# A Fourier layer with group norm: weight loads on another queue, GpSimd's copies behind two normalisations, and a new order in the tiles of an image

### What does this kernel compute?

```python
x_ft = jnp.fft.rfft2(x, axes=(-2, -1))
top = jnp.einsum('bixy,ioxy->boxy', x_ft[:, :, :MX, :MY], w1)
bot = jnp.einsum('bixy,ioxy->boxy', x_ft[:, :, H - MX:, :MY], w2)
out_ft = jnp.zeros((B, C, H, W // 2 + 1), dtype=x_ft.dtype)
out_ft = out_ft.at[:, :, :MX, :MY].set(top)
out_ft = out_ft.at[:, :, H - MX:, :MY].set(bot)
x_spec = jnp.fft.irfft2(out_ft, s=(H, W), axes=(-2, -1))
x_loc = jnp.einsum('oi,bixy->boxy', conv_w, x) + conv_b[None, :, None, None]
h = jax.nn.gelu(x_spec + x_loc + x, approximate=False)
g = h.reshape(B, GROUPS, C // GROUPS, H, W)
mu = g.mean(axis=(2, 3, 4), keepdims=True)
var = g.var(axis=(2, 3, 4), keepdims=True)
g = (g - mu) / jnp.sqrt(var + EPS)
return g.reshape(B, C, H, W) * gn_w[None, :, None, None] + gn_b[None, :, None, None]
```

### What does the change do?

SyncE instead of ScalarE loads pieces 2 and 3 of the first weights, piece 2 behind the last tile of x. In the pixel stage the loads behind the stores of tiles 0 and 1 are issued one store sooner. GpSimd copies the high part of the first half of quarter 1 already at the end of the image before, and its low part only when the first two normalisations are done. TensorE makes the rows of a quarter behind the first pixels of a tile instead of ahead of them, except in tile 0; ScalarE writes the high parts of tiles after the second between the two halves of a tile, and VectorE subtracts, from tile 1 on, behind the first half's statistics.

```diff
@@ -372,6 +372,9 @@
                 sp.dma_start(ring[r], x_b[:, bass.ds(b, 1), t * TILE:(t + 1) * TILE]
                              .rearrange("p a n -> p (a n)")).then_inc(ring_in[r], 16)
 
+            load_weights(sp, 0, 2)
+            sp.wait_ge(a_sums, B * A_TILES // SLOTS_A * SLOTS_A)
+            load_weights(sp, 0, 3)
             sp.wait_ge(a_sums, B * A_TILES)
             load_weights(sp, 1, 0)
             sp.wait_ge(a_modes, B)
@@ -430,7 +433,9 @@
                     fetch_modes(sp, n + 2)
                 for t in range(TILES):
                     store(b, t)
-                    if t >= BEHIND:
+                    if 1 <= t <= BEHIND:
+                        next_load(b, t - 1)
+                    elif t > BEHIND + 1:
                         next_load(b, t - BEHIND)
                 for t in range(TILES - BEHIND, TILES):
                     next_load(b, t)
@@ -582,9 +587,12 @@
                 b = at_ring(image, 0)[0]
                 for t in range(TILES):
                     nxt = t // SL_TILES + 1
-                    if t % SL_TILES == 0 and not (last and nxt == SL):
+                    new_slice = t % SL_TILES == 0 and not (last and nxt == SL)
+                    if new_slice and t == 0:
                         kh_inverse(b + nxt // SL, nxt % SL)
                     pixels(image, 2 * t)
+                    if new_slice and t > 0:
+                        kh_inverse(b + nxt // SL, nxt % SL)
                     if t == 0 and not first:
                         pixels(image, 1, (0,))
                         group_mean(b - 1)
@@ -623,9 +631,8 @@
             for piece in range(PIECES):
                 for b in range((B - 1) * piece // PIECES, (B - 1) * (piece + 1) // PIECES):
                     keep_cols(b, range(SETS))
-                if piece == PIECES - 1:
-                    act.wait_ge(a_sums, B * A_TILES // SLOTS_A * SLOTS_A)
-                load_weights(act, 0, piece)
+                if piece < PIECES // 2:
+                    load_weights(act, 0, piece)
             act.wait_ge(a_sums, B * A_TILES)
             load_weights(act, 1, 1)
             act.wait_ge(a_modes, B)
@@ -665,9 +672,9 @@
                 for t in range(TILES):
                     r = at_ring(image, t)[1]
                     nxt = t // SL_TILES + 1
-                    if t % SL_TILES < JJ and not (last and nxt == SL):
-                        high_parts(b + nxt // SL, nxt % SL, t % SL_TILES)
                     for g in (2 * t, 2 * t + 1):
+                        if g % 2 == (t > 1) and t % SL_TILES < JJ and not (last and nxt == SL):
+                            high_parts(b + nxt // SL, nxt % SL, t % SL_TILES)
                         if not first and t + LEAD in ACT_NORMS:
                             norm(before(image), t + LEAD, g % 2)
                         act.wait_ge(pre, GROUPS_B * b + g + 1)
@@ -772,12 +779,13 @@
                     nc.vector.tensor_scalar(minus_shift, shift, -1.0, None, ALU.mult).then_inc(flipped, 1)
                 for t in range(TILES):
                     nxt = t // SL_TILES + 1
-                    if t % SL_TILES < JJ and not (last and nxt == SL) and (t > 0 or first):
-                        low_parts(b + nxt // SL, nxt % SL, t % SL_TILES)
                     if not first and t in DVE_NORM_AT:
                         norm(before(image), DVE_NORM_AT[t])
                     r = at_ring(image, t)[1]
                     for g in (2 * t, 2 * t + 1):
+                        if (g % 2 == (t > 0) and t % SL_TILES < JJ and not (last and nxt == SL)
+                                and (t > 0 or first)):
+                            low_parts(b + nxt // SL, nxt % SL, t % SL_TILES)
                         dve.wait_ge(gelu, GROUPS_B * b + g + 1)
                         for k in range(2):
                             o = g % 2 * GRP + k * BANK
@@ -847,12 +855,15 @@
                 pool.wait_ge(rstd_done, b + 1)
                 pool.sem_inc(pool_turn, 1)
 
-            def copies(b, sl, jj):
+            def copies(b, sl, jj, hi=True, lo=True):
                 n = JJ * (SL * b + sl) + jj
                 part = [rows[sl % 2][32 * i:32 * i + 32, :, 64 * jj:64 * jj + 64] for i in range(4)]
-                pool.wait_ge(high, QUAD * (n + 1))
-                pool.sem_inc(pool_turn, 1)
-                nc.gpsimd.tensor_copy(part[1], part[0].bitcast(F32)).then_inc(copied, 1)
+                if hi:
+                    pool.wait_ge(high, QUAD * (n + 1))
+                    pool.sem_inc(pool_turn, 1)
+                    nc.gpsimd.tensor_copy(part[1], part[0].bitcast(F32)).then_inc(copied, 1)
+                if not lo:
+                    return
                 pool.wait_ge(low, QUAD * (n + 1))
                 pool.wait_ge(copied, 2 * n + 1)
                 pool.sem_inc(pool_turn, 1)
@@ -863,12 +874,18 @@
             def image(b, last):
                 for sl in range(1, SL):
                     for jj in range(JJ):
-                        copies(b, sl, jj)
+                        if b > 0 and (sl, jj) == (1, 0):
+                            pool.wait_ge(normed, len(DVE_NORMS) * (b - 1) + LEAD)
+                            copies(b, sl, jj, hi=False)
+                        else:
+                            copies(b, sl, jj)
                         if (sl, jj) == (SL - 1, 0) and not last:
                             permute(b + 1)
                 if not last:
                     for jj in range(JJ):
                         copies(b + 1, 0, jj)
+                    copies(b + 1, 1, 0, lo=False)
+                    pool.wait_ge(copied, 2 * JJ * (SL * (b + 1) + 1) + 1)
                 root(b)
 
             pool.wait_ge(first_real, 1)
```

### Where does the old version spend its time?

The page is one execution under the profiler, slowest core; times in us unless marked ns, Lnnn a source line. Parts: engine busy times, 40 slices in busy tenths (PEclk is TensorE's granted clock), DMA queues, the critical chain, the costliest instruction groups (busy, mean ns, idle before and its releaser), DMA issues. The chain is left out here.

```text
span 2224.7 us, 30222 instructions
## 1 busy us (share of the span) xinstructions
PE 1888.0 (85%) x11844; PEld 1047.4 (47%) x11844; DVE 1608.3 (72%) x2218; ACT 1235.9 (56%) x1471; POOL 594.7 (27%) x306
## 2 busy tenths in 40 slices
PE   6878877887887598989999989889899999898990
PEld 2333433333335455555555555555555555555550
DVE  2433443343345479898998998998989989999883
ACT  0221121131133466777777767867777777777772
POOL 0000000000000243353434434434344344344420
PEclk9999999999999799999999999999999999999995
DMA  9999999999997925999999999999999999999897
GB/s 381 408 410 408 407 408 406 409 409 406 408 406 319 349 108 205 408 367 365 425 368 386 405 364 395 393 369 426 351 374 404 363 397 394 364 426 369 362 416 321
DMA packets 168877, 837.59 MB, mean 376 GB/s; under 512 B 15136, under 2 KB 36512, under 8 KB 102176
## 3 DMA queue, kind: packets, MB, share of 16 engines
q1 hardware_dynamic: 167296, 822.82, 93.0%
q10 hardware_dynamic: 1440, 12.85, 1.4%
HBM read 562.97 MB, written 272.63 MB: 376 GB/s over the span
## 5 line engine op out<-in xcount | busy, mean ns | idle before, releaser
L562 PE MATMUL ps_main<-head,mix 128*128 128x512 f32 x1664 | 873.3, 612 | 66.9 <-DMA head<-in_x 45.0
L575 PE MATMUL ps_main<-idft_w,row_modes 128*128 128x256 f32 x2048 | 793.1, 474 | 0.0
L575 PEld LDWEIGHTS ps_main<-idft_w,row_modes 128*128 128x128 f32 x2048 | 383.5, 192 | 470.9 <-issue 470.9
L784 DVE BATCH_NORM_STATS2 stats<-head 128x6 f32<-128x512 f32 x832 | 521.3, 681 | 89.5 <-ACT head L675 87.3
L675 ACT ACTIVATE head<-ps_main,params 128x1024 f32<-128x1024 f32 x416 | 459.6, 1112 | 211.2 <-PE ps_main L575 208.9
L855 POOL CAST row_modes<-row_modes 32x2048 fp32r<-32x2048 f32 x128 | 252.4, 1972 | 1095.9 <-ACT row_modes L651 1080.1
L760 DVE TENSOR_TENSOR row_modes<-ps_slice,row_modes 32x512 fp32r<-32x512 f32 x512 | 352.8, 689 | 26.9 <-ACT row_modes L651 9.3
L615 ACT COPY spec<-cols 32x512 f32<-32x512 f32 x62 | 66.6, 1075 | 546.0 <-DVE cols L721 544.8
L859 POOL CAST row_modes<-row_modes 32x2048 fp32r<-32x2048 f32 x128 | 285.8, 2233 | 247.4 <-DVE row_modes L760 235.8
L651 ACT CAST row_modes<-ps_slice 32x512 fp32r<-32x512 f32 x512 | 307.4, 600 | 78.0 <-PE ps_slice L534 68.6
L463 PE MATMUL ps_extra<-head,dft_h 64*64 64x512 f32 x2048 | 252.1, 620 | 81.3 <-DMA head<-in_x 75.6
(11 more groups left out here) (54 smaller groups left out, 876.2 us busy)
## 6 DMA issues: line engine op xcount, KB each, us to landing
head<-in_x SPq DMA_DIRECT2D x464, 1024.0 KB, 11.1
out<-head SPq DMA_DIRECT2D x208, 1024.0 KB, 12.7
tail<-in_x SPq DMA_DIRECT2D x48, 1024.0 KB, 12.2
out<-tail SPq DMA_DIRECT2D x48, 1024.0 KB, 12.3
head<-in_w ACTq DMA_DIRECT2D x6, 2048.0 KB, 11.3
modes<-mixed_modes SPq DMA_DIRECT2D x124, 64.0 KB, 6.1
head<-in_w SPq DMA_DIRECT2D x2, 2048.0 KB, 13.7
mixed_modes<-spec SPq DMA_DIRECT2D x3, 1024.0 KB, 5.4
```

The lines of the kernel that those rows point to most:

```text
L562: pe.matmul(ps_main[:, 2 * (g % 2) + k, :], mix[:], ring[r][:, o:o + BANK], start=True, stop=True, skip_group_check=True)
L575: mm = pe.matmul(bank[:, a * W:(a + 1) * W], rows[sl % 2][:, row, :], idft_w[:], start=False, stop=True, skip_group_check=True)
L784: nc.vector.bn_stats(stats[:, 2 * g + k, :], ring[r][:, o:o + BANK]).then_inc(bn, 1)
```

### What were the times without the change?

| what | value |
|---|---|
| median of 3 runs | 2234.17 us (2233.5 to 2236.03) |
| the profiled execution | 2226.46 us, span 2224.7 us |
| busy: TensorE, VectorE, ScalarE, GpSimd | 85%, 72%, 56%, 27% of the span |
| data moved | 837.59 MB, mean 376 GB/s |
| granted TensorE clock, mean | 0.962 of full |

### What did the forecast say?

It took loads of x to bound the first stage and each image's beginning to be the pixel stage's weak point. 2234 - 9 (weights) - 30 (15 beginnings) = 2195 us, with some loss to later copies 2200, range 2178 to 2226.

### Faster or slower?

New time over old: 0.9711, so faster.

The changed kernel takes 2170.33 us (2167.9 to 2172.58) against 2234.57 us: the ratio is 0.9711, 95% interval 0.9694 to 0.9728, so 64 us or 2.9% faster. The profiled executions differ by less, 2172.58 against 2226.46 us, since the one of before was 8 us under the median of its kernel.

A forecast was written before the change was run, and what follows sets the result against it.

The forecast's parts named there:

- The term of the weights: First stage: weight pieces 2 and 3 behind the last tile of x leave the stretch the loads fill, 9 us.
- The term of the pixel stage: Beginning of each image: normalisations and a load come sooner, 2 us gained at each of 15 beginnings, 30 us.
- the 4 us: Image's beginning: freed normalisations (1.5 us), tile 3's ahead of four subtractions, load one store sooner: some 4 us earlier in all.
- The halving: Pixel stage: later loads keep pace and transfers run nearly full, so half of some 4 us counts, 2 us an image.
- The wait of TensorE for tile 5's load: Image's beginning: the load tile 5 needs goes out late, at 1136.80, so TensorE stands still 3.40 us at 1145.08.
- The rival: Pixel stage: held-back copies and later subtractions bring tile 4's rows some 3 us later every image, 2270 us; slower chance 0.08.

### Why was the prediction right in its direction and too small in its size?

**The main cause.** Most of the 64 us is GpSimd standing aside. In the kernel before, three of its copies ran beside VectorE's work at every image's beginning and made it 4.6 us longer: the shift, a step on 128x1 elements that ends the statistics, took 1.72 us instead of 0.22, the first two normalisations 4.18 instead of 2.60, the third 2.85 instead of 1.33. The first stores of an image, and the loads behind them, wait for these steps, so the transfers run below their full 426 GB/s in the meantime; in the rest of the image they are full in both kernels (422 to 430 GB/s). An image moves 32 MB in loads and stores of 1024 KB and 8 x 64 KB of modes, 34.1 MB or 80 us at that rate; what it takes beyond was 8.5 us before and 5.6 us after. With the copies alone changed the kernel took 2184.89 instead of 2238.03 us, 53 us less; with them alone put back into the changed kernel, 2212.11 instead of 2170.33 us, 42 us more.

The Trainium skill, in "SBUF — State Buffer", section "Who interferes with whom", says that VectorE and GpSimd share one pair of ports, that an instruction of VectorE in a two-port mode or with two inputs from SBUF wants it, and that whoever comes second waits for the whole instruction of the other. This trace agrees: the shift ended 0.02 us behind the copy beside it, and a copy that started 0.10 us behind a normalisation took 2.99 us instead of 1.89.

**The term of the weights.** The prediction counted 9 us for taking two pieces of 2 MB out of the stretch that the loads of x fill. With the old queue put back the kernel took 2182.95 us, 12.6 us more, and adding the new queue to the changed copies took 2184.89 us to 2170.51, 14.4 us less (10.5 us when each is set against the kernel before that ran beside it, 2238.03 and 2234.13 us). The mechanism was right, the size 1.5 to 5 us too small.

**The term of the pixel stage was mis-sized, 2 us an image instead of 2.9, and laid mostly to the wrong step.** The prediction put together 1.5 us for two freed normalisations, four subtractions that no longer stand ahead of the normalisation of tile 3, and a load issued one store sooner, and took half of 4 us. Two parts of this failed. First, the normalisations: GpSimd's copies cost 4.6 us, not 1.5, because the shift and the third normalisation were held up too; the prediction read one of the three rows. Second, the loads and the order, to which it gave the rest of the 4 us, gave nothing beside the rest: with copies and weights alone changed, in the old order of loads and tiles, the kernel took 2170.51 us against 2170.33 for the whole change. The new order did bring the normalisation of tile 3 forward, to 12.4 us behind the aggregation of the statistics instead of 15.4 with the copies alone changed, but there it stood beside another copy and took 2.69 us instead of 1.35, and an image was no shorter for it. That the 4 us are near the 4.5 us by which the third normalisation ended sooner is luck, since most of them were put down to parts that gave nothing. The halving was the smaller error: for these 4.5 us an image became 2.9 us shorter, 64% of it.

**The wait of TensorE for tile 5's load** (3.40 us), by which the prediction told what the late load does, was not what an image paid. It went with the copies alone changed, and it went with everything but the copies changed. With the copies alone changed the load was issued 17 us behind the aggregation instead of 21.7, although it stood behind the store of tile 3 as before, since tile 3 was normalised sooner. With the copies put back and the load in its new place it was issued at 16.3 us, and the longest wait of an image fell from 3.2 to 1.7 us (medians of 14 images); yet an image took 88.2 us, hardly less than the 88.5 of before. What the transfers lose in that run they lose ahead of this wait: in the mean of 14 images they move 161 and 305 GB/s in the windows from 4 to 20 us behind the aggregation, and 425 to 427 in the next 24 us. Nor is TensorE free of the loads: in the image of the changed kernel that answers to the one with the 3.40 us, it waited four times for 0.26 to 1.33 us, 2.6 us together (0.44 to 1.40 us, 3.5 us together, with the copies alone changed). The transfers still set the pace. The clock differed too: in the 8 us around the long wait the granted clock was 0.79, a mix of 1.2 and 2.4 GHz after TensorE had stood still; in the windows of the changed kernel that answer to these it is 1.00, 2.4 GHz throughout.

**The rival,** that withheld copies would bring the rows of tile 4 some 3 us later, did not come. With the whole change TensorE waited 6.4 us in all for the low parts' copies in the 1240 us from 860 on, under 0.5 us an image.

**What stays open.** Putting only the loads back, in the new order within the tiles, cost 22 us (2192.8 us), while loads and order put back together cost nothing. So the new order wants the earlier loads. The trace shows one wait of TensorE of 3.2 us or more in each of 14 images of that run, the one looked at being for the first pixels of tile 4, ahead of which the old order has 2.0 us of row transform, and a granted clock of 0.53 in the 8 us from that wait on (mean of 14 images about there 0.74, and 0.96 with the whole change). That this wait and this clock make up the 22 us is not shown, since no run changed them alone; nor is it known what part the clock has in the main gain. The time of the copies alone (53 us) is more than the traces' 15 x 3.05 = 46 us; the profiled execution of the kernel before was 8 us under its median, and its first aggregation, at 848.81, was 5 to 6 us earlier than in the two other traces with the old weights' queue (854.16 and 855.08). Where the longer executions lose this was not traced. How the 4.6 us divide between shift and normalisations was not separated either.

### What carries over to other kernels?

Compare every instruction's time with the shortest of its own line: here one line with two durations (0.22 and 1.72 us for a single element per partition) was the sign of a neighbour in the way, and the steps on the path from the last statistics to the first store were the ones worth freeing. Withholding a copy for a few microseconds cost little here (6.4 us of waiting in 1240 us), since its reader mostly came later anyway. A wait that stands out need not be the price: the 3.40 us for which TensorE stood still could shrink to 1.57 us with an image only 0.3 us shorter, since the transfers had lost their time ahead of it. When a change has several parts, put parts back and also run them alone: undoing the loads seemed to cost 22 us, and yet the loads and the order gave nothing that copies and weights did not.

### What did the hardware show beyond this?

A step on 128x1 elements was held up for as long as a copy of 32x2048 elements ran, 1.5 us of waiting for 0.22 us of work. The subtractions that read one input from PSUM were not: beside a copy, two of them took 1.40 us, 0.70 each, as without one.

A steady mix of loads and stores moved 426 GB/s in windows of 8 us, more than the 408 GB/s of the first stage (660 to 680 us of the kernel before), which almost only reads.
